# VectorE's drains between dependent steps replaced by waits on semaphores that count those steps

### Which function is being tuned?

```python
def _pk(x, Wq_pk, pk_keys):                       # 8 heads, 64 keys in each of two halves
    q = (x @ Wq_pk).reshape(b, n, P, HEADS, DIM_KEY).transpose(2, 0, 1, 3, 4)
    sim = jnp.einsum('pbnhd,pkhd->pbnhk', q, pk_keys)
    scores, idx = jax.lax.top_k(sim, 16)
    index = idx[0][..., :, None] + (idx[1] * 64)[..., None, :]       # 16 x 16 candidates
    score = scores[0][..., :, None] + scores[1][..., None, :]
    final_scores, pk_idx = jax.lax.top_k(score, 16)                  # the best 16 of them
    return jax.nn.softmax(final_scores), jnp.take_along_axis(index, pk_idx, axis=-1)

q = (x @ Wq).reshape(b, n, HEADS, DIM) * DIM ** (-0.5)
kv_scores, indices = _pk(x, Wq_pk, pk_keys)
k = jnp.einsum('bnhk,bnhkd->bnhd', kv_scores, keys_table[ind])       # ind: index in a head's 4096 rows
v = jnp.einsum('bnhk,bnhkd->bnhd', kv_scores, values_table[ind])
out = causal_softmax_attention(q, k, v) @ Wo
```

### What does the change do?

All drains inside `select`, `rank_side`, `list_rows`, `weigh` and `attend` of VectorE go; the one before the loop stays. Steps now count up a semaphore when they end (`step` for a selection, `summed` for the weighed sums, `negmax2` for one reduction), and a reader waits for the count of the very step that it needs. `STAGES` lists the counted steps, `step(b, k, name, x)` gives the count. At the end of each pass of the loop VectorE drains once, and clears and sets the two counters, so that all these waits are on constants. A few instructions change place: in slot 4 of a selection the first two `max_index` come ahead of the candidates, `spot` moves from slot 9 to 10 between two dependent steps, and the small `min` that makes `negmax` moves from slot 6 of the attention to slot 7.

```diff
+COMMON = (("top", 6), ("cut", 6), ("top2", 6), ("cand", 1), ("idx2", 1), ("best", 3))
+AFTER = (("cand1", 3), ("best2", 3), ("cand2", 3), ("picked", 1))
...
+                def after_step(name, y=0):
+                    dve.wait_ge(s["step"], step(b, k, name, y))
+
                 if sub == 0:
                     hold(dve, s["sims_sb"], i * (2 * HEADS) + (b * HEADS + k + 1), passed["dve"])
                     for t, a in SIX:
-                        nc.vector.max(val[:, t, a, 0:8], Sk[:, t, a, :])
+                        nc.vector.max(val[:, t, a, 0:8], Sk[:, t, a, :]).then_inc(s["step"], 1)
                 if sub in (1, 2):
-                    if sub == 1:
-                        dve.drain()
+                    after_step("top", 3 * sub - 1)
...
                 if sub == 3:
-                    dve.drain()
-                    for t, a in SIX:
-                        nc.vector.max(val[:, t, a, 8:16], S2[:, t, a, :])
+                    for y, (t, a) in enumerate(SIX):
+                        if y % 3 == 0:
+                            after_step("cut", y + 2)
+                        nc.vector.max(val[:, t, a, 8:16], S2[:, t, a, :]).then_inc(s["step"], 1)
                 if sub == 4:
-                    dve.drain()
+                    after_step("top2", 1)
+                    for t, a in SIX[0:2]:
+                        nc.vector.max_index(idx[:, t, a, 8:16], val[:, t, a, 8:16], S2[:, t, a, :])
+                    after_step("top2", 5)
...
                 if sub in (7, 9):
-                    dve.drain()
                     y = (sub - 7) // 2
                     for t in range(TILES):
-                        nc.vector.match_replace((cand1, cand2)[y][:, t, :], best[:, t, 8 * y:8 * y + 8], (cand, cand1)[y][:, t, :], LOWEST)
+                        if t < 2:
+                            after_step(("best", "best2")[y], 2 * t)
+                        nc.vector.match_replace((cand1, cand2)[y][:, t, :], best[:, t, 8 * y:8 * y + 8], (cand, cand1)[y][:, t, :],
+                                                LOWEST).then_inc(s["step"], 1)
...
                 if sub == 17:
-                    dve.drain()
-                    nc.vector.tensor_tensor(near2[:], near4[:, :, :, 0:2], near4[:, :, :, 2:4], ALU.min)
+                    after_step("near4")
+                    nc.vector.tensor_tensor(near2[:], near4[:, :, :, 0:2], near4[:, :, :, 2:4], ALU.min).then_inc(s["step"], 1)
                 if sub == 18:
-                    dve.drain()
+                    after_step("near2")
                     nc.vector.tensor_tensor(rank[:], near2[:, :, :, 0], near2[:, :, :, 1], ALU.min).then_inc(s["rank"], 1)
...
                 for r in ((4,), (8, 12))[half]:
-                    if r > 4:
-                        dve.drain()
                     for y in range(4):
+                        if r > 4 and y % 2 == 0:
+                            dve.wait_ge(s["summed"], 8 * (3 * g + t) + r - 8 + y + 2)
                         last = nc.vector.scalar_tensor_tensor(out=part[t][:, y, :], in0=rows[t][:, r + y, :], scalar=share[j][:, t, r + y:r + y + 1],
                                                               in1=part[t][:, y, :], op0=ALU.mult, op1=ALU.add)
+                        if r < 12:
+                            last.then_inc(s["summed"], 1)
...
                 if sub == 6:
                     dve.wait_ge(s_sim[1], n + 1)
-                    nc.vector.tensor_reduce(negmax[:, 2, :], Ck[0:HALF, 0:198].rearrange("p (k t) -> p k t", t=HALF), AX.X, ALU.max, negate=True)
-                    dve.drain()
+                    nc.vector.tensor_reduce(negmax[:, 2, :], Ck[0:HALF, 0:198].rearrange("p (k t) -> p k t", t=HALF), AX.X, ALU.max,
+                                            negate=True).then_inc(s["negmax2"], 1)
+                if sub == 7:
+                    dve.wait_ge(s["negmax2"], n + 1)
                     nc.vector.tensor_tensor(negmax[:, :, 1], negmax[:, :, 1], negmax[:, :, 2], ALU.min).then_inc(s["negmax"], 1)
...
+                dve.drain()
+                dve.wait_ge(s["step"], step(2, 2, "near4"))
+                dve.wait_ge(s["summed"], 48 * NG)
+                dve.sem_clear(s["step"])
+                dve.sem_clear(s["summed"])
+                dve.sem_inc(s["step"], step(0, 2, "near4"))
```

More of the change, by code:

```diff
@@ L33 @@
 WEIGH = (6, 23, 39, 54, 71, 86, 108, 123, 136)
+COMMON = (("top", 6), ("cut", 6), ("top2", 6), ("cand", 1), ("idx2", 1), ("best", 3))
+AFTER = (("cand1", 3), ("best2", 3), ("cand2", 3), ("picked", 1))
+STAGES = {"d": COMMON + AFTER + (("place", 1), ("key", 1), ("near", 3), ("shift", 1), ("near8", 3), ("near4", 1), ("near2", 1)),
+          "g": COMMON + (("bits", 1),) + AFTER + (("cells", 1), ("packed", 1), ("chosen", 1), ("six", 6), ("rest", 6), ("six2", 6),
+                                                   ("high", 1), ("weight", 1), ("g_total", 1), ("g_inv", 1))}
 EPS = 1e-5
@@ L579, in main @@
                  "q_ps", "q_sb", "v_ps", "v_sb", "negmax", "att_exp", "ln_sums", "inv_sums", "pt0", "pt0_sb",
-                 "pt1", "pt1_sb", "pv", "o_sb"]
+                 "pt1", "pt1_sb", "pv", "o_sb", "step", "summed", "negmax2"]
         s = {n: sem("m_" + n) for n in names}
@@ L636, in turned_until, with step @@
             return b * ND + sum(kind == "d" for kind, x in PHASES[:k])
+        def step(b, k, name, x=0):
+            size = [sum(n for _, n in STAGES[kind]) for kind, _ in PHASES]
+            names = [n for n, _ in STAGES[PHASES[k][0]]]
+            ahead = sum(n for _, n in STAGES[PHASES[k][0]][:names.index(name)])
+            return b * sum(size) + sum(size[:k]) + ahead + x + 1
         def turned_rows(q, slot):
@@ L1085, in select @@
                     for t, a in SIX:
-                        nc.vector.max(val[:, t, a, 0:8], Sk[:, t, a, :])
+                        nc.vector.max(val[:, t, a, 0:8], Sk[:, t, a, :]).then_inc(s["step"], 1)
                 if sub in (1, 2):
-                    if sub == 1:
-                        dve.drain()
+                    after_step("top", 3 * sub - 1)
                     for t, a in SIX[3 * sub - 3:3 * sub]:
                         nc.vector.max_index(idx[:, t, a, 0:8], val[:, t, a, 0:8], Sk[:, t, a, :])
-                        nc.vector.match_replace(S2[:, t, a, :], val[:, t, a, 0:8], Sk[:, t, a, :], LOWEST)
+                        nc.vector.match_replace(S2[:, t, a, :], val[:, t, a, 0:8], Sk[:, t, a, :], LOWEST).then_inc(s["step"], 1)
                 if sub == 3:
-                    dve.drain()
-                    for t, a in SIX:
-                        nc.vector.max(val[:, t, a, 8:16], S2[:, t, a, :])
+                    for y, (t, a) in enumerate(SIX):
+                        if y % 3 == 0:
+                            after_step("cut", y + 2)
+                        nc.vector.max(val[:, t, a, 8:16], S2[:, t, a, :]).then_inc(s["step"], 1)
                 if sub == 4:
-                    dve.drain()
+                    after_step("top2", 1)
+                    for t, a in SIX[0:2]:
+                        nc.vector.max_index(idx[:, t, a, 8:16], val[:, t, a, 8:16], S2[:, t, a, :])
+                    after_step("top2", 5)
                     for a, rws, cols, at in CAND:
@@ L1102, in select @@
                         two = val[:, :, 1, 0:cols].unsqueeze(2).broadcast_to([128, TILES, rws, cols])
[L1103 to L1106, removed]
+                        last = nc.vector.tensor_tensor(out, one, two, ALU.add)
+                    last.then_inc(s["step"], 1)
@@ L1107, in select @@
+                if sub == 5:
+                    for t, a in SIX[2:6]:
+                        last = nc.vector.max_index(idx[:, t, a, 8:16], val[:, t, a, 8:16], S2[:, t, a, :])
+                    last.then_inc(s["step"], 1)
                 if sub in (6, 8):
-                    dve.drain()
                     y = (sub - 6) // 2
                     for t in range(TILES):
-                        nc.vector.max(best[:, t, 8 * y:8 * y + 8], (cand, cand1)[y][:, t, :])
+                        if y == 0 and t == 0:
+                            after_step("cand")
+                        if y == 1 and t < 2:
+                            after_step("cand1", 2 * t)
+                        nc.vector.max(best[:, t, 8 * y:8 * y + 8], (cand, cand1)[y][:, t, :]).then_inc(s["step"], 1)
@@ L1117, in select, with rank_side @@
                 if kind == "d":
-                    rank_side(i, b * ND + x, sub, Sk)
+                    rank_side(i, b * ND + x, sub, Sk, after_step)
                 else:
-                    list_rows(i, b * NG + x, x, sub)
-            def rank_side(i, e, sub, Sk):
+                    list_rows(i, b * NG + x, x, sub, after_step)
+            def rank_side(i, e, sub, Sk, after_step):
                 if sub == 9:
                     nc.vector.tensor_tensor(below[:], best[:], best[:, :, 0:1].broadcast_to([128, TILES, TOP]), ALU.subtract).then_inc(s["below"], 1)
+                if sub == 10:
```

(95 more changed lines are left out.)

### What does the profiler show before the change?

How to read it: one execution, slowest core, us unless ns; L and a number is a source line. 1 busy time by engine, 2 the same in 40 slices (tenths; PEclk the granted TensorE clock), 3 DMA queues, 4 the chain that set the end, 5 groups by cost and what they waited for, 6 DMA issues and landing times. The chain is left out here.

```text
span 5971.7 us, 117833 instructions
## 1 busy us (share of the span) xinstructions
PE 5421.9 (91%) x28374; PEld 3314.9 (56%) x28374; DVE 5011.5 (84%) x22531; ACT 3083.5 (52%) x7946; POOL 3479.0 (58%) x3205
## 2 busy tenths in 40 slices
PE   5548999999999999999999999999999999999978
PEld 3434555555555555555555555555555555555547
DVE  4569988998988988889899899888988989989960
ACT  2324555555555555555555555555555555555540
POOL 0006676576665665667657666666566675765720
PEclk7558999999999999999999999999999999999985
DMA  3015555655555556555555565555555655556535
GB/s 85 16 47 144 151 156 142 162 152 148 154 151 146 155 147 164 149 154 150 149 148 153 151 161 152 148 154 147 151 152 151 157 147 151 156 141 161 154 99 147
DMA packets 465131, 851.31 MB, mean 143 GB/s; under 512 B 146349, under 2 KB 339825, under 8 KB 450225
## 3 DMA queue, kind: packets, MB, share of 16 engines
q1 hardware_dynamic: 363057, 635.60, 40.2%
q0 software_dynamic: 101376, 207.82, 13.7%
HBM read 726.37 MB, written 79.00 MB: 135 GB/s over the span
## 5 line engine op out<-in xcount | busy, mean ns | idle before, releaser
L791 POOL DMA_INDIRECT rows<-tabg,row_of x3168 | 3466.0, 1094 | 2235.9 <-issue 1391.6
L902 PE MATMUL bank<-wt,tbl 128*128 128x384 f32 x7044 | 2882.8, 491 | 0.0
L1058 ACT ACTIVATE wt<-bank 128x384 f32<-128x384 f32 x3520 | 1726.9, 491 | 2052.2 <-PE bank L930 1977.7
L902 PEld LDWEIGHTS bank<-wt,tbl 128*128 128x128 f32 x7044 | 1252.8, 192 | 241.7 <-ACT wt L1058 8.5
L926 PE MATMUL bank<-pairs,sel_score 128*128 128x384 f16 x3520 | 1164.2, 331 | 32.5 <-issue 27.9
L930 PE MATMUL bank<-drop,out 128*128 128x384 f16 x3520 | 1154.6, 328 | 8.9 <-DVE drop L1244 8.9
L1244 DVE TENSOR_TENSOR drop<-rep 128x1536 f16<-128x1536 f16 x882 | 833.8, 945 | 23.6 <-issue 14.3
L1231 DVE SCALAR_TENSOR_TENSOR part<-rows,share,part 128x128 f32<-128x128 f32 x2376 | 674.2, 345 | 57.4 <-ACT part L1028 27.9
L926 PEld LDWEIGHTS bank<-pairs,sel_score 128*128 128x128 f16 x3520 | 364.0, 103 | 436.9 <-ACT wt L1058 88.4
L930 PEld LDWEIGHTS bank<-drop,out 128*128 128x128 f16 x3520 | 348.5, 99 | 429.5 <-issue 402.2
L865 PE MATMUL bank<-kT,qT 64*66 64x66 f32 (+1 forms) x2148 | 422.1, 278 | 4.0 <-ACT qT L998 2.0
(11 more groups left out here) (179 smaller groups left out, 6790.7 us busy)
## 6 DMA issues: line engine op xcount, KB each, us to landing
tbl<-in_table SPq DMA_DIRECT2D x448, 512.0 KB, 4.2
rep<-rk_d SPq DMA_DIRECT2D x444, 384.0 KB
rows<-tabg,row_of POOLq DMA_INDIRECT x3168
pairs<-split SPq DMA_DIRECT2D x888, 48.0 KB
rep<-rk_d SPq DMA_DIRECT2D x444, 48.0 KB
kv_d<-kv_s SPq DMA_DIRECT2D x111, 192.0 KB, 2.4
kT<-kv_d SPq DMA_DIRECT2D x180, 99.0 KB
vT<-kv_d SPq DMA_DIRECT2D x180, 99.0 KB
```

Of the source, the lines that this page charges most:

```text
L791: pool.indirect_dma_start(rows[t][:, r, :], None, tabg[x], bass.IndirectOffsetOnAxis(ap=row_of[x][:, t, r:r + 1], axis=0)).then_inc(d_rows ...
L902: last = nc.tensor.matmul(kv_b[p][:, 0:BLK], tbl[p][:, c, :], wt[c % 4][:], start=(c == 0), stop=(c == CHUNKS - 1))
L1058: nc.scalar.activation(wt[c % 4][:], score_b[c % 3][:, 0:BLK], ACT.Exp).then_inc(s["probs"], 1)
```

### How long did it take before?

| what | value |
|---|---|
| time, median of 3 runs | 5975.34 us (5970.73 to 5975.89) |
| the profiled execution's own time | 5973.39 us |
| its span | 5971.7 us |
| TensorE matmul busy | 5421.9 us, 91% |
| VectorE busy | 5011.5 us, 84% |
| ScalarE busy | 3083.5 us, 52% |
| GpSimd busy | 3479.0 us, 58% |
| mean granted TensorE clock | 0.938 of full speed |

### What was predicted before the run?

TensorE was taken to carry the loop, idle about 5%, mostly behind VectorE. Half of its 178.5 us behind VectorE plus a few microseconds of a ScalarE copy made 95 us, so 5880 us, between 5800 and 5985 us.

### Faster or slower?

The edit cost 1.3% of the run time.

The changed kernel takes 6049.76 us (median of four runs, 6043.77 to 6053.70) against 5973.03 us before: the ratio is 1.0127, with a 95% interval of 1.0115 to 1.0139. It is slower by 1.3%, where 1.6% faster was forecast.

What follows compares the result with a forecast made beforehand.

Steps and rivals of the forecast that it cites:

- so VectorE, in these stretches, is what ends last, and the change acts there: TensorE's idle time in the loop: 99.0 us behind VectorE's ranks, 79.5 behind its weighed sums, 34.0 behind a following ScalarE copy.
- strongest way to a slower kernel: VectorE's 1,100 waits cost 0.1 us more than drains; later negmax minimum holds ScalarE, then TensorE; near 6030 us; slower: 0.16.
- The forecast of 190 us: VectorE's gain from 3,410 drains costing about 290 us: two thirds become free, a third still cost about a drain.
- forecast at 95 us: Gain reaching the end: half of TensorE's 178.5 us behind VectorE, plus a few microseconds of the ScalarE copy.

### Why was the prediction wrong?

**The main cause.** The drains were also the breaks in which GpSimd's gathers got through. Without them VectorE runs long stretches of steps with two SBUF inputs, the gather instruction goes from 1094 to 1248 ns, the last gathers of a tile fall behind a burst of SyncE's transfers (ranks, spread for the masks), and ScalarE waits 218.5 us in 5 ms for rows, in stalls of about 7 us. TensorE starves for 121.0 us and then runs for a while at the lower clock: its idle time is as before, 249 us of 5 ms, but the granted clock is 0.96 on average in place of 0.98, and it does 1.4% fewer matmuls in that time. With half of the gathers left out, the same change took the kernel from 5975.4 to 5825.3 us; with the drains put back in the weighed sums alone, it took 5863.2 us, and ScalarE's waits for rows were down to 13.3 us.

**The step that failed** is "so VectorE, in these stretches, is what ends last, and the change acts there": the prediction took TensorE's waits behind VectorE for the only place at which the change would act. For the kernel before it named the right waits. But it took the gathers of GpSimd for a fixed quantity off the path: they were in time, and half of them left out made no difference (ratio 0.9998). Nothing in the forecast asked what VectorE's drains gave to another engine, and GpSimd, at 58% busy, seemed to have time to spare. What it had was time in the mean; each tile's rows have a moment at which ScalarE takes them. At 1164 ns a gather, with the sums drained, this was nearly met (13.3 us of waits in 5 ms); at 1248 ns it was missed by about 7 us, 33 times.

**What a wait costs** was a worry that the runs do not bear out. The prediction's strongest way to a slower kernel, waits on the step directly ahead that cost 0.1 us more than a drain and a `negmax` minimum that comes too late, ends near 6030 us, close to the measured 6050, by a mechanism that did not happen. After the change VectorE is idle for 2.8 us before 102 steps of `rank`, 0.03 us apiece where the drains took 0.08, and ScalarE's wait for `negmax` goes from 97.0 to 102.1 us. The kernel with both still in, and only the sums drained, is the one that took 5863.2 us. That the number was near is luck.

**What VectorE gains** was mis-sized, downwards. The forecast of 190 us counted the idle gaps of two thirds of the drains. VectorE's waits for other engines rose from 246 to 790 us in 5 ms, of which about 66 us is that 1.4% less work was done: some 480 us were freed. The forecast left out what drains cost besides gaps: the busy time of the same 22,531 instructions fell by 269 us. About half of that is that neighbours overlap more, and half that the instructions themselves are shorter (a MAX8 on the candidates 204 ns in place of 215).

**What reaches the end** was forecast at 95 us, half of what TensorE waited behind VectorE. With half of the gathers left out it is 150 us, with the sums drained 113 us. TensorE's wait for VectorE fell from 178.5 to 70.4 us in 5 ms in the changed kernel. Of the 150 us about 100 are idle time of TensorE (249 us before, 146 after, in 5 ms); the rest is busy time, at a granted clock of 0.99 in place of 0.98, which the forecast did not have. So this part of the mechanism was right and nearly right in size; it was the loss elsewhere that decided.

**Neither half of the change shows it alone.** With only the sums' drains replaced the kernel took 5962.6 us (ratio 0.9980), with only the others replaced 5863.2 us (0.9815), with both 6049.8 us (1.0127). Two gains add up to a loss, and the gathers show why: 1114 ns with the first alone, 1164 ns with the second, 1248 ns with both.

What stays open: how the 7 us of a stall divide between late issue and the queue. Issuing one of SyncE's bursts per block five slots later took the time from 6049.8 to 5965.4 us with gathers just as slow (1245 ns); the other bursts were not moved.

### What carries over to other kernels?

Before taking breaks out of a busy VectorE, look at what GpSimd does beside it: if it gathers, a drain may be what lets it through, and the place tried here, among steps with two SBUF inputs, was enough. Judge an engine off the path by the moments at which its results are taken and by what else is in the DMA queues then, not by its busy share. And when a change is made of two parts, time each alone: here both were gains, and only the sum was a loss.

### What did the runs show of the hardware?

- A break in VectorE's stretch is enough to let a gather through, and it need not be a drain: gathers beside an eight-step weighed sum took 1.94 us with waits for two steps back, 1.10 us with one wait for the step directly ahead (one pause of 0.035 us in a sum), and 0.98 us with the drains (two pauses). Where only the sums had lost their breaks and their neighbours kept the drains, it was 1.35 us.
- Six MAX8 with one input each, without a break between them, hardly held up a gather (0.95 us beside them in the changed kernel).
- A wait on the step directly ahead left VectorE idle for about 0.03 us (2.8 us for 102 `rank` steps), a drain for 0.084 us (30.2 us for 358).
- A stall can cost TensorE more than itself: after a gap of 3.51 us the clock was at the lower of its two levels, and a pair of matmuls took 1.65 us where it had taken 0.81. Shorter stalls mostly did not do this: with one wait in each sum ScalarE still waited 115.4 us for rows, 3.4 us at a time, and the granted clock stayed at 0.98, where waits of 6.6 us at a time (218.5 us) went with 0.96.
